# The causal mask of the diagonal blocks: set on GpSimd in the exponentials instead of by TensorE in the scores

### Which function is being tuned?

```python
x = L0_attn_x                                  # (8, 4096, 1024) f32
xn = layernorm(x)
# attention: 16 heads of 64, ONE key and value head, causal
q, k, v = ...                                  # of layernorm(xn)
sim  = q k^T * scale
sim  = where(key > query, -max, sim)           # causal mask
attn = softmax(sim)
s = layernorm((attn v) w_out^T)
# FFN with weights and activations rounded to blockwise FP4
g = silu(fp4_linear(silu(fp4_linear(xn, w_gate)) * fp4_linear(xn, w_up), w_down))
return x + s * g
```

### What was edited?

The two matmuls of each diagonal step that add a triangle of -1e30 to the scores (identity as one operand, `maskT` as the other) are gone. Instead GpSimd, in a loop over the 256 diagonal steps, waits for the step's exponential and sets to zero, in the bf16 exponentials of both heads, the entries whose key comes after the query (`affine_select` over 128 x 2 x 128). The value matmuls of a diagonal step wait for that on a new semaphore, `mask_po`. `make_plan` is told of it: a diagonal step's score matmuls are costed without the mask, and its value matmuls may be placed once the new event "M" is reached, 0.7 us behind the exponential; the orders of all engines follow from that. The tile `maskT` and its two set-up instructions are dropped.

```diff
--- before.py
+++ after.py
@@ -213,7 +213,7 @@
                     ops += [("OP", 4 * (s - 1) + i, h) for i in range(4) for h in range(2)]
         can_qk = qk < NE and steps[qk][0] <= swept and (qk < 2 or at("E", qk - 2) <= t)
         n = 0 if pv == NE else steps[pv][0] * 8 + steps[pv][1]
-        can_pv = pv < qk and at("E", pv) <= t and (
+        can_pv = pv < qk and at("M", pv) <= t and (
             steps[pv][2] > 0 or n == 0 or at("norm", n - 1) <= t)
         job = None
         m = cur[0] if cur else len(jobs)
@@ -235,7 +235,7 @@
             last_bg = False
             pe.append(("QK", qk))
             c = cols(qk)
-            d = (c * .42 + (128 * .84 if steps[qk][2] >= 4 * steps[qk][0] else 0)) / 1000 + .2
+            d = c * .42 / 1000 + .2
             done[("QK", qk)] = t + d + .33
             qk += 1
             return d
@@ -285,6 +285,8 @@
             ac.append(("E", ex))
             d = .17 + .83 * cols(ex) * 2 / 1000
             done[("E", ex)] = t + d + .2
+
+            done[("M", ex)] = t + d + (.9 if steps[ex][2] >= 4 * steps[ex][0] else .2)
             ex += 1
             return d
         if nwo < 17 and at("w", nwo) <= t and (nwo < 13 or job_at("pe", "WO", nwo - 4) <= t):
@@ -472,7 +474,6 @@
         with ExitStack() as stA:
             def sba(name, shape, dt=F32):
                 return stA.enter_context(nc.sbuf_tensor(name, shape, dt))
-            maskT = sba("maskT", [128, 128], BF16)
             blk2 = sba("blk2", [128, 2], BF16)
             onesb = sba("onesb", [128, 128], BF16)
             scol = sba("scol", [128, 1])
@@ -562,6 +563,7 @@
         o_out = sem("o_out")
 
         c_po = sem("c_po")
+        mask_po = sem("mask_po")
 
         dstep = sem("dstep")
         mv_ve = sem("mv_ve")
@@ -637,7 +639,7 @@
             return 0, 8
 
         units = [(0, 4), (4, 4), (8, 3), (11, 4), (15, 4), (19, 3)]
-        NPO = 16
+        NPO = 14
 
         block = st.enter_context(nc.Block())
 
@@ -652,7 +654,6 @@
             n += step(po.memset(epsT[:], EPS))
             n += step(po.memset(eps2T[:], EPS * EPS))
             n += step(po.memset(identb[:], 0.0))
-            n += step(po.memset(maskT[:], -1e30))
             n += step(po.memset(onesb[:], 1.0))
             n += step(po.memset(blk2[:], 0.0))
             n += step(po.memset(blk2[0:64, 0:1], 1.0))
@@ -665,9 +666,16 @@
             n += step(po.memset(nbias[:], 0.0))
             n += step(po.affine_select(out=identb[:], in_=identb[:], compare_op=ALU.not_equal,
                                        fill=1.0, base=0, pattern=[[-1, 128]], channel_multiplier=1))
-            n += step(po.affine_select(out=maskT[:], in_=maskT[:], compare_op=ALU.is_ge, fill=0.0,
-                                       base=-1, pattern=[[-1, 128]], channel_multiplier=1))
             assert n == NPO
+
+            for e, (s, w, k) in enumerate(steps):
+                if k < 4 * s:
+                    continue
+                tile = expb[:, e % NB, :, sl(k - 4 * s)]
+                po.wait_ge(ex_ac, e + 1)
+                po.affine_select(out=tile, in_=tile, compare_op=ALU.is_ge, fill=0.0, base=0,
+                                 pattern=[[0, 2], [1, 128]],
+                                 channel_multiplier=-1).then_inc(mask_po, 1)
 
         @block.sync
         def _(sp):
@@ -1428,7 +1436,6 @@
             def qk(e):
                 s, w, k = steps[e]
                 j = max(k - 4 * s, 0)
-                diag = k >= 4 * s
                 simp = ps_a if e % 2 == 0 else ps_b
                 if w == 0 and k == 0:
                     pe.wait_ge(bg_ve, job_of[("G1", s)] + 1)
@@ -1437,11 +1444,7 @@
                 for h in range(2):
                     r = pe.matmul(simp[:, h, 128 * j:512], KT2[64 * h:64 * h + 64, sl(k)],
                                   QT[64 * h:64 * h + 64, s % 2, w, 128 * j:512],
-                                  start=True, stop=not diag, skip_group_check=True)
-                if diag:
-                    for h in range(2):
-                        r = pe.matmul(simp[:, h, sl(j)], identb[:], maskT[:], start=False,
-                                      stop=True, skip_group_check=True)
+                                  start=True, stop=True, skip_group_check=True)
                 r.then_inc(qk_pe, 1)
 
             def pv(e):
@@ -1450,6 +1453,9 @@
                 kvmax = 4 * (s + 1)
                 j0 = 128 * max(k - 4 * s, 0)
                 pe.wait_ge(ex_ac, e + 1)
+                if k >= 4 * s:
+
+                    pe.wait_ge(mask_po, 4 * n + k - 4 * s + 1)
                 if k == 0 and n > 0:
                     pe.wait_ge(aon_ve, n)
                 pe.matmul(ao0[:, j0:512], VhX[:, k, 0:128], expb[:, e % NB, 0, j0:512],
```

### What did one profiled run look like?

One profiled execution on the slowest core, in us unless ns is written; L12 is line 12 of the kernel. 1 busy time (PEld: TensorE's weight loads), 2 busy tenths in 40 slices (PEclk: granted clock), 3 DMA queues, 4 the chain that ended last, 5 costly groups with the idle time before them and its releaser, 6 DMA issues.

```text
span 2742.1 us, 41512 instructions; the slowest of 8 cores (2730.1 to 2742.1 us)
## 1 busy us (share of the span) xinstructions
PE 2375.5 (87%) x13128; PEld 996.5 (36%) x13128; DVE 2030.6 (74%) x2364; ACT 1765.6 (64%) x2148; POOL 4.2 (0%) x20
## 2 busy tenths in 40 slices
PE   2898989899899899989888539999999999999997
PEld 1443333233233233323222114444444444444443
DVE  5688785774956963897950338888888888888885
ACT  0557889999899899999999224444444444444442
POOL 0000000000000000000000000000000000000000
PEclk9898999999999999999999869999999999999998
DMA  7312120110211210221210351111111111111111
GB/s 155 115 55 66 36 89 17 66 59 25 90 38 47 78 32 9 78 88 48 86 42 1 123 180 35 57 57 50 54 54 51 52 55 55 52 54 54 54 47 46
DMA packets 53358, 167.85 MB, mean 61 GB/s; under 512 B 6304, under 2 KB 10400, under 8 KB 52000
## 3 DMA queue, kind: packets, MB, share of 16 engines
q1 hardware_dynamic: 52704, 165.17, 19.2%
q10 hardware_dynamic: 448, 0.03, 0.0%
HBM read 122.19 MB, written 42.99 MB: 60 GB/s over the span
## 4 chain that ended last, share of the span: by engine, by line
PE 45%; DVE 28%; issue 14%; ACT 9%; DMA 3%; SPq 1%; DVEq 1%; ACTq 0%
PE ps_o L1455 8%; PE ps_o L1399 7%; PE ps_o L1457 6%; PE ps_a L1438 5%; PE ps_b L1438 4%; ACT expb L1228 4%; DVE hu L1088 4%; DVE hg L1086 4%; PE ps_b L1486 3%; PE ps_b L1489 3%; PE ps_a L1489 2%; PE ps_a L1486 2%; DVE hq L1113 2%; DVE hm L1075 2%; DVE hg L1100 2%
## 5 line engine op out<-in xcount | busy, mean ns | idle before, releaser
L1228 ACT ACTIVATE expb<-ps_a,nbias 128x1024 bf16<-128x1024 f32 x576 | 621.0, 1078 | 78.9 <-PE ps_a L1438 38.0
L1228 ACT ACTIVATE expb<-ps_b,nbias 128x1024 bf16<-128x1024 f32 (+1 forms) x576 | 593.9, 1031 | 46.1 <-PE ps_b L1438 17.5
L1455 PE MATMUL ps_o<-expb,VhX 128*128 128x512 bf16 (+3 forms) x1152 | 441.6, 384 | 7.4 <-DVE AOn L957 3.6
L1457 PE MATMUL ps_o<-expb,VhX 128*128 128x512 bf16 (+3 forms) x1152 | 433.3, 378 | 0.0
L1486 PE MATMUL ps_b<-wg_sb,xqF 128*128 128x512 bf16 (+1 forms) x768 | 299.6, 390 | 38.4 <-ACT hu L1277 37.5
L1520 PE MATMUL ps_o<-wd_sb,hqT 128*128 128x512 bf16 x1408 | 311.1, 381 | 1.6 <-ACT hqT L1285 1.6
L1486 PE MATMUL ps_a<-wg_sb,xqF 128*128 128x512 bf16 (+1 forms) x768 | 279.4, 364 | 26.3 <-DMA wu_sb<-wquT_s 26.3
L1489 PE MATMUL ps_b<-wu_sb,xqF 128*128 128x512 bf16 (+1 forms) x768 | 295.9, 386 | 0.0
L1489 PE MATMUL ps_a<-wu_sb,xqF 128*128 128x512 bf16 (+1 forms) x768 | 279.3, 364 | 0.0
L1438 PE MATMUL ps_b<-QT,KT 64*128 64x512 bf16 (+2 forms) x1152 | 218.8, 374 | 60.8 <-ACT expb L1228 54.1
L1438 PE MATMUL ps_a<-QT,KT 64*128 64x512 bf16 (+1 forms) x1152 | 226.2, 386 | 36.5 <-ACT expb L1228 28.7
(11 more groups left out here) (135 smaller groups left out, 3473.2 us busy)
## 6 DMA issues: line engine op xcount, KB each, us to landing
x_t<-L_attn_x SPq DMA_DIRECT2D x32, 512.0 KB, 4.4
xr<-L_attn_x SPq DMA_DIRECT2D x32, 512.0 KB, 4.4
out<-g_sb SPq DMA_DIRECT2D x32, 512.0 KB, 3.0
xv<-L_attn_x SPq DMA_DIRECT2D x30, 512.0 KB, 3.5
qv<-L_ffn_w_gate SPq DMA_DIRECT2D x22, 512.0 KB, 3.6
qv<-L_ffn_w_up SPq DMA_DIRECT2D x22, 512.0 KB, 3.5
qv<-L_ffn_w_down SPq DMA_DIRECT2D x16, 704.0 KB, 4.3
s_s<-st_s SPq DMA_DIRECT2D x32, 256.0 KB, 2.0
```

The source lines that it names most:

```text
L1228: ac.activation(expb[:, e % NB, :, j0:512], simp[:, :, j0:512], AF.Exp, bias=nbias[:, s % 2, w:w + 1]).then_inc(ex_ac, 1)
L1455: pe.matmul(ao0[:, j0:512], VhX[:, k, 0:128], expb[:, e % NB, 0, j0:512], start=(k == 0), stop=(k == kvmax - 1), skip_group_check=True)
L1457: pe.matmul(ao1[:, j0:512], VhX[:, k, 64:192], expb[:, e % NB, 1, j0:512], start=(k == 0), stop=(k == kvmax - 1), skip_group_check=True).t ...
```

### How fast was the old version?

| | us |
|---|---|
| median of 3 runs (2743.21 to 2846.34) | 2744.2 |
| profiled execution, its own time | 2743.62 |
| its span (slowest core; the cores lie at 2730.1 to 2742.1) | 2742.1 |
| TensorE busy / weight loads | 2375.5 / 996.5 |
| VectorE / ScalarE / GpSimd busy | 2030.6 / 1765.6 / 4.2 |

### What was expected?

Around the change ScalarE was taken to set the pace over long rows of full blocks, TensorE near the diagonal. The sum was 2744 - 23 (mask matmuls) + 5 (select latency) = 2726 us, range 2702 to 2754.

### What happened to the run time?

About level: a run takes 0.40% more time than it did.

The changed kernel took 2759.38 us as the median of 20 runs, against 2745.11 us for the kernel before in as many; the ratio is 1.0040 with a 95% interval of 1.0031 to 1.0049, so it is slower by about 11 us.

What follows compares the result with a forecast made beforehand.

Steps and rivals of the forecast that it cites:

- Taking out the mask matmuls brings 23 us: Diagonal blocks: dropping 512 mask matmuls returns at most 31 us, at least about half of ScalarE's 25 us mask waits.
- A select takes 0.4 to 0.5 us and is off the path by itself: GpSimd, otherwise idle: 256 added selects, 128 us in all, off the path by themselves; only their latency counts.
- The value matmul of a diagonal block may start some 0.7 us later: TensorE, fixed order: six exponential buffers and the next pair's scores mostly cover the delay; about 5 us lost at pair ends.
- VectorE has slack, so the saving would pass through to the end: End of attention: VectorE has no work left in the last 50 us, so the saving reaches the unchanged second half.
- the strongest way to slower: Selects late behind VectorE's memory work, TensorE stalled 0.3 us per diagonal block: 77 us, about 2803 us; slower overall 0.05.

### Why was the prediction wrong?

The forecast was 2726 us, 19 us faster; the kernel became 11 us slower. The main cause: GpSimd's selects are held up behind VectorE's operations on SBUF, and TensorE, which takes its instructions in a fixed order, stands still for them. With VectorE's rounding of the FFN weights replaced by equally long reductions, which don't hold a select up, the change no longer cost time (4 us faster by the medians, no difference by the ratios) instead of 11 us; with selects that nobody waits for, in the order of work of the kernel before, the kernel took 0.9952 of the time before.

The sum, point by point:

- *Taking out the mask matmuls brings 23 us.* Right in direction, too large. The matmuls left out, in the order of work of the kernel before, brought 11 to 15 us. The range given was 31 us of TensorE time down to about half of the 25 us that ScalarE waited for masks; what came out lies at its lower end. ScalarE's waits for masks went, but its waits for the scores rose from 55.5 to 76.7 us: an exponential that waited for a mask behind the scores mostly waits for the scores next. Idle time put down to one instruction is not what its removal returns.
- *A select takes 0.4 to 0.5 us and is off the path by itself.* Half right. It takes 0.406 us where VectorE does nothing, and with the selects on a scratch tile they cost nothing. But the mean on the path was 0.62 us; 82 of the 256 took over 0.45 us, the longest 1.84 us.
- *The value matmul of a diagonal block may start some 0.7 us later; six buffers and the next pair's scores cover most of that; 5 us are given back.* This is the step that failed. Buffers help ScalarE to run ahead only if TensorE issues the next scores, and these stand behind the waiting value matmul in its order. TensorE waited 29.2 us for selects, 26.1 us of it for selects of more than 0.45 us, and ScalarE then for the scores. In the new order of work, planned with that 0.7 us, the selects that TensorE waits for cost some 17 us (0.9978 of the time before without any select, 1.0040 with them) in place of the 5 us; 10 to 15 us of that is the hold-up behind VectorE. For selects that run freely 5 us would have been of the right size: with the rounding done in reductions TensorE waited 8.2 us for them, and the change came out 2 to 7 us worse against its base than the new order without mask and select did against its own.
- *The new order of work* had no term of its own in the sum. Without mask or select it took 0.9978 of the time before, where the old order took 0.9961 and, with selects that nobody waits for, 0.9952: some 5 to 9 us lost. With neither mask nor select the last sweep took 288.6 us in the new order and 283.9 us in the old one, and from 1230 to 1500 us the granted clock was 0.94 to 0.95 in the new order and 0.96 in the old one. Why that order is worse was not separated, and no run isolates what the clock adds. With the selects on the path and the old order the change lost about as much, 10 us: what the 0.7 us allowance saves in waiting, the order takes back.
- *VectorE has slack, so the saving would pass through to the end.* The premise holds: with the mask matmuls left out, the last exponential came 12.8 us earlier and the end 11 to 15 us. But behind the last exponential the changed kernel took 1224.6 us (median of the cores) instead of 1221.1 us; why these 3.5 us were lost there, no run shows.

By the ratios, the steps from one run to the next are -11 us (matmuls), +5 us (order) and +17 us (waiting for selects), together the +11 us measured; by the medians the first two are -15 and +9 us. That they add up proves nothing further, since each starts where the one before it ends.

The hold-up was named as the strongest way to slower, priced at 0.3 us for every one of 256 blocks, 77 us, and left as unlikely. The trace of the kernel before could have shown that it was likely: of the 1340 us from 160 to 1500 us, VectorE before the change spent 324 us in the four tensor_tensor lines of the rounding and 180 us in other operations from SBUF to SBUF of the kinds that then held selects up, together 38%; 82 of the 256 selects took over 0.45 us. The price was too high, since only 50 of the 256 selects made TensorE wait.

This could have been looked up. The Trainium skill, on the page "SBUF — State Buffer" in the section "Who interferes with whom", says that a VectorE instruction with two SBUF inputs contends with a GpSimd instruction that reads SBUF, that two-port modes do so too, and that a reduction never does on trn2. The trace agrees on the first and the last: a select takes 1.11 us in the mean beside tensor_tensor and 0.41 us beside reductions. On the second it shows 0.77 us beside the tensor_scalar operations, but not the mode that these ran in.

### What carries over to other kernels?

Work that moved to an idle engine was free here only where nobody waited for it: where a strictly ordered, nearly full engine waits for the result, look at the latency and not at the busy share. Before giving GpSimd a small job on SBUF that is on a path, look at what VectorE does in that stretch: beside two-operand operations on SBUF a job of 0.41 us took up to 1.84 us here, a little longer than they do. And read a wait that a change is to remove together with what comes next: here 25 us of waits for the mask returned only 11 to 15 us, since the exponential then waited for the scores.

### What did the runs show of the hardware?

- A select that was held up ended 0.262 to 0.267 us behind the end of the VectorE operation (5th to 95th percentile of the 82 of one core), whatever its own duration. In the stretch shown, with VectorE's operations back to back, one select got through for each of them.
- VectorE was held up too, but by little: an operation on SBUF that began while a select was under way took up to 0.25 us longer than the same operation without one; one tensor_tensor took 1.42 instead of 1.22 us. Over a core this comes to some 3 us, the whole rise of the summed durations of VectorE's operations, from 2099 to 2102 us.
- tensor_tensor operations with one operand in PSUM, and reductions from SBUF, leave a select at 0.41 us. With the rounding done in reductions of the same length the mean select fell from 0.62 to 0.44 us.
